# A recommender tower: first table by high and low parts, a reordered first chunk and last chunk

## The edit

The first table is split into its high and low part too, in two pieces ahead of the others, and its lookup uses the parts like the rest; 20 small products run ahead of it. The weights' loads are put between loads of indices. The first gram goes behind the ninth lookup step, the second and third lookup of the second chunk go forward, and ScalarE evicts these three in two halves (new tiles, then old ones). Layer 2's second part stands behind the second half gram and the turned pairs. The last chunk's lookups go forward and its end is reordered. The row buffer `kept` of the last product is gone; PSUM holds it. ScalarE's order follows that of TensorE.

```diff
@@ -83,7 +83,8 @@
 
 LEAD = (0, 2, 6, 12, 20)
 
-SPLIT = list(range(1, NO)) + [0]
+FIRST_PARTS = 2
+WARM_UP = 20
 
...
@@ -249,16 +251,16 @@
             sp.dma_start(w3[:, :], t_["w3"].to_broadcast([P, H2])).then_inc(s_row2, 16)
             load_ids(9)
             load_ids(10)
-            sp.wait_ge(s_low, NO)
+            sp.wait_ge(s_low, split_count(NO - 1))
             sp.sem_inc(s_carrier["sp"], 1)
             load_dense_z(0)
-            sp.dma_start(w1[:, 0:FULL, :], t_["w1"][0:FULL * P, :].rearrange("(k p) n -> p k n", p=P)).then_inc(s_w, 16)
             sp.dma_start(w1[0:ZT[-1][1], FULL, :], t_["w1"][FULL * P:PAIRS, :]).then_inc(s_w, 16)
             sp.dma_start(w1[:, NZ, :], t_["w1"][PAIRS:PAIRS + D, :]).then_inc(s_w, 16)
+            load_ids(11)
+            sp.dma_start(w1[:, 0:FULL, :], t_["w1"][0:FULL * P, :].rearrange("(k p) n -> p k n", p=P)).then_inc(s_w, 16)
+            load_ids(12)
             sp.dma_start(w2[:, :, :], t_["W_top2"].rearrange("(k p) n -> p k n", p=P)).then_inc(s_w, 16)
             load_dense_x(1)
-            for e in range(11, STEP0[2]):
-                load_ids(e)
             for c in range(1, CHUNKS):
...
 
-            def low(n):
-                j = SPLIT[n]
-                dve.wait_ge(s_high, n + 1)
+            def low_first(part):
+                k = slice(part * KT // FIRST_PARTS, (part + 1) * KT // FIRST_PARTS)
+                dve.wait_ge(s_high, part + 1)
+                nc.vector.tensor_tensor(table[:, 0, 1, k, :], raw[0][:, k, :],
+                                        table[:, 0, 0, k, :].bitcast(F32), ALU.subtract).then_inc(s_low, 1)
+
+            def low(j):
+                dve.wait_ge(s_high, split_count(j))
                 nc.vector.tensor_tensor(table[:, j, 1, :, :], raw[j][:, :, :],
...
@@ -345,32 +353,33 @@
                 dve.wait_ge(s_mlp, m * MLP_USES + T1 + t + 1 if m < CHUNKS - 1 else last(t + 1))
                 if n == 0:
                     dve.wait_ge(s_base, 2)
-                else:
-                    dve.wait_ge(s_y, n)
-                dve.sem_inc(s_carrier["dve"], 1)
-                nc.vector.tensor_tensor(kept[:, :], bank[:, 0:H2], bias2[:, :], ALU.max).then_inc(s_kept, 1)
+                    dve.sem_inc(s_carrier["dve"], 1)
+                nc.vector.tensor_tensor(bank[:, 0:H2], bank[:, 0:H2], bias2[:, :], ALU.max).then_inc(s_kept, 1)
                 dve.wait_ge(s_kept, n + 1)
-                nc.vector.tensor_tensor_reduce(kept[:, :], kept[:, :], w3[:, :], 1.0, base[:, :], ALU.mult, ALU.add,
+                nc.vector.tensor_tensor_reduce(bank[:, 0:H2], bank[:, 0:H2], w3[:, :], 1.0, base[:, :], ALU.mult, ALU.add,
                                                y[:, n:n + 1]).then_inc(s_y, 1)
 
             nc.vector.memset(ps_gram[:, :, :], 0.0).then_inc(s_zero, 1)
             dve.wait_ge(s_const, 1)
             nc.vector.tensor_copy(first[:, :], first_i[:, :]).then_inc(s_first, 1)
-            make_units(0)
+            make_units(0, range(0, 4))
+            low_first(0)
+            make_units(0, range(4, 6))
+            low_first(1)
+            make_units(0, range(6, KT))
             for e in range(1, STEP0[1]):
-                for n in range(len(STEPS[e][2])):
-                    low(STEPS[e][2][n] - 1)
+                for j in STEPS[e][2]:
+                    low(j)
                 make_units(e)
-            low(NO - 1)
             dve.wait_ge(s_const, 3)
             dve.sem_inc(s_carrier["dve"], 1)
             make_units(STEP0[1])
             make_units(STEP0[1] + 1)
+            make_units(STEP0[1] + 2)
             pack(0)
-            make_units(STEP0[1] + 2)
-            pack(1)
             make_units(STEP0[1] + 3)
             row_constants()
+            pack(1)
             for c in range(1, CHUNKS - 1):
                 make_units(STEP0[c] + 4)
                 make_units(STEP0[c + 1])
@@ -380,8 +389,8 @@
                 finish((c - 1) * CT, layer2_bank(0))
                 if c + 2 < CHUNKS:
                     make_units(STEP0[c + 1] + 3)
+                pack(c * CT + 1)
                 finish((c - 1) * CT + 1, layer2_bank(1))
-                pack(c * CT + 1)
             pack(TILES - 2)
             finish(TILES - 4, layer2_bank(0))
...
@@ -391,8 +400,12 @@
 
         @block.scalar
         def _(act):
-            def high(n):
-                j = SPLIT[n]
+            def high_first(part):
+                k = slice(part * KT // FIRST_PARTS, (part + 1) * KT // FIRST_PARTS)
+                act.wait_ge(s_raw[0], 16)
...
@@ -414,6 +427,14 @@
                     nc.scalar.copy(xt[:, s:s + CS, a:a + f].rearrange("p s f -> p f s"),
                                    ps_lk[e % LB][:, 0:f * CS].rearrange("p (f s) -> p f s", f=f)).then_inc(s_lk, 1)
 
+            def evac_new(e):
+
+                act.wait_ge(s_unit_used, (e + 1) * KT // USE)
+                nc.scalar.copy(xt[:, CS:N, NG + 1 + STEPS[e][2][0]], ps_lk[e % LB][:, CS:N])
+
+            def evac_old(e):
+                nc.scalar.copy(xt[:, 0:CS, NG + 1 + STEPS[e][2][0]], ps_lk[e % LB][:, 0:CS]).then_inc(s_lk, 1)
...
@@ -546,37 +581,28 @@
             relu1(c - 1, 3)
             evac_group(a + 1, 2)
             evac_zt(a)
-            last_relu1(0, 0)
-            last_relu1(0, 1)
             evac_group(a + 1, 3)
-            last_relu1(0, 2)
-            last_relu1(0, 3)
+            for j in range(T1):
+                last_relu1(0, j)
             evac_zt(a + 1)
             for j in range(T1):
                 last_relu1(1, j)
 
...
-            def lookup_first():
-                pe.wait_ge(s_raw[0], 16)
-                for k in range(KT):
-                    pe.wait_ge(s_unit, k + 1)
-                    m = nc.tensor.matmul(ps_lk[0][:, :], raw[0][:, k, :], onehot[:, k, :].bitcast(F32),
-                                         start=(k == 0), stop=(k == KT - 1))
-                    if k % USE == USE - 1:
-                        m.then_inc(s_unit_used, 1)
-
-            def lookup(e):
+            def warm_up():
+                for _ in range(WARM_UP):
+                    nc.tensor.matmul(ps_zt[:, 0:P], ident[:, :], ident[:, :], start=True, stop=True)
+
+            def lookup(e, ks=range(KT)):
                 c, w, tables = STEPS[e]
-                if e >= LB:
+                if e >= LB and ks[0] == 0:
                     pe.wait_ge(s_lk, e - LB + 1)
-                if c == 0:
-
-                    pe.wait_ge(s_low, tables[-1])
-                elif e == STEP0[2]:
-
-                    pe.wait_ge(s_low, NO)
-                for k in range(KT):
+                if 0 < e < STEP0[1]:
+                    pe.wait_ge(s_low, split_count(tables[-1]))
+                for k in ks:
+                    if e == 0 and k % (KT // FIRST_PARTS) == 0:
+                        pe.wait_ge(s_low, k // (KT // FIRST_PARTS) + 1)
...
@@ -680,7 +706,8 @@
 
 
             pe.wait_ge(s_ident, 2)
-            lookup_first()
+            warm_up()
+            lookup(0)
             turn(0, 0)
             lookup(1)
             lookup(2)
@@ -694,24 +721,24 @@
             turn(1, 0)
             lookup(7)
             e = STEP0[1]
+            lookup(e)
             gram(0, 0)
             turn(1, 1)
-            lookup(e)
+            lookup(e + 1)
             turn(1, 2)
             gram(0, 1)
+            lookup(e + 2, range(0, KT // 2))
             turn(1, 3)
-            lookup(e + 1)
+            lookup(e + 2, range(KT // 2, KT))
             gram(1, 0)
-            lookup(e + 2)
+            turn_pairs(0)
+            turn(2, 0)
             gram(1, 1)
 
 
             for c in range(1, CHUNKS - 1):
                 a, e, f = c * CT, STEP0[c], STEP0[c + 1]
-                turn_pairs(a - 2)
-                if c == 1:
-                    turn(a, 0)
-                else:
+                if c > 1:
                     turn(a, 3)
                 lookup(e + 3)
                 turn_pairs(a - 1)
@@ -721,12 +748,16 @@
                 if c == 1:
                     turn(a, 2)
                     pe.wait_ge(s_cols, 16)
+                    pe.wait_ge(s_base, 2)
                     pe.wait_ge(s_w, 16 * 4)
                 layer1(c - 1, 0)
                 if c == 1:
                     turn(a, 3)
-                gram(a, 0)
-                lookup(f)
+                    lookup(f)
+                    gram(a, 0)
+                else:
+                    gram(a, 0)
+                    lookup(f)
                 turn(a + 1, 0)
                 layer1(c - 1, 1)
                 turn(a + 1, 1)
@@ -739,18 +770,15 @@
                 layer2(c - 1, 0)
                 gram(a + 1, 0)
                 turn(a + 2, 0)
-                if c + 2 < CHUNKS:
-                    lookup(f + 2)
-                    turn(a + 2, 1)
+                lookup(f + 2)
+                turn(a + 2, 1)
+                gram(a + 1, 1)
+                turn(a + 2, 2)
+                turn_pairs(a)
                 layer2(c - 1, 1)
```

(138 more changed lines are left out.)

## What the kernel has to compute

```python
# r_dense_x [2048,128]; ids [2048,26]; 26 tables of 1000 to 125000 rows x 128; all f32
e = stack([tbl_f[ids[:, f]] for f in range(26)], axis=1)       # [2048, 26, 128]
c = concatenate([e, r_dense_x[:, None, :]], axis=1)            # [2048, 27, 128]
z = einsum('bfd,bgd->bfg', c, c)[:, TRIU_I, TRIU_J]            # [2048, 351]
h = concatenate([z, r_dense_x], axis=1)                        # [2048, 479]
h = maximum(h @ W_top1 + b_top1, 0)                            # W_top1 [479, 512]
h = maximum(h @ W_top2 + b_top2, 0)                            # W_top2 [512, 256]
y = h @ W_top3                                                 # W_top3 [256, 1]
```

## The kernel as it stood

| What | Before |
|---|---|
| Time, median of 3 runs | 365.92 us |
| Profiled execution's own time | 367.2 us |
| Its span | 365.5 us |
| TensorE matmul busy | 333.9 us (91%) |
| GpSimd busy | 261.3 us (72%) |
| VectorE busy | 184.6 us (50%) |
| ScalarE busy | 178.6 us (49%) |
| Gathers | 256, mean 1,016 ns, 260.0 us |
| First lookup (16 matmuls) | 9.2 us, mean 741 ns |
| Other lookups (704 matmuls) | 156.3 us, mean 376 ns |
| Granted TensorE clock, 70 to 80 us | 0.66 |
| Granted TensorE clock, 320 to 365.5 us | 1.00 |
| TensorE busy, 260 to 300 us | 39.15 of 40 us |
| TensorE busy, 320 to 340 us | 17.25 of 20 us |

### Its profile

The page is one execution under the profiler, slowest core; times in us unless marked ns, Lnnn a source line. Parts: engine busy times, 40 slices in busy tenths (PEclk is TensorE's granted clock), DMA queues, the critical chain, the costliest instruction groups (busy, mean ns, idle before and its releaser), DMA issues.

```text
span 365.5 us, 12436 instructions
## 1 busy us (share of the span) xinstructions
PE 333.9 (91%) x5536; PEld 274.7 (75%) x5536; DVE 184.6 (50%) x439; ACT 178.6 (49%) x234; POOL 261.3 (72%) x265
## 2 busy tenths in 40 slices
PE   1999889698999999999999999989999999988876
PEld 0488768486887888877887888867888788867675
DVE  3699954535356635465356645564365653321322
ACT  2499731544535834284435835265334835273412
POOL 6778877777777777777777777777777777777200
PEclk9999999879999999999999999999999999999999
DMA  7979493243243333334143333234243212222100
GB/s 233 344 216 250 114 299 105 54 107 95 54 124 82 81 95 95 85 79 124 52 126 86 79 94 98 78 81 115 62 121 92 66 48 73 54 52 60 37 4 3
DMA packets 19657, 37.59 MB, mean 103 GB/s; under 512 B 5557, under 2 KB 8501, under 8 KB 19604
## 3 DMA queue, kind: packets, MB, share of 16 engines
q1 hardware_dynamic: 11412, 20.00, 18.8%
q0 software_dynamic: 8192, 16.79, 17.4%
HBM read 36.77 MB, written 0.01 MB: 101 GB/s over the span
## 4 chain that ended last, share of the span: by engine, by line
POOL 47%; PE 31%; issue 16%; DMA 3%; ACT 2%; DVE 0%; DVEq 0%
POOL rows L276 47%; PE ps_lk L588 10%; PE ps_gram L614 6%; PE ps_mlp L641 3%; PE ps_zt L641 3%; DMA rows<-in_tbl,gather_ids 3%; PE ps_tr L599 3%; PE ps_zt L648 1%; PE ps_mlp L648 1%; PE ps_lk L661 1%; ACT xt L414 1%; DMA gather_ids<-in_ids_gather 1%; PE ps_lk L676 1%; PE ps_tr L676 1%; PE ps_zt L628 0%
## 5 line engine op out<-in xcount | busy, mean ns | idle before, releaser
L276 POOL DMA_INDIRECT rows<-in_tbl,gather_ids x256 | 260.0, 1016 | 78.8 <-issue 76.8
L311 DVE TENSOR_SCALAR onehot<-ids 128x512 fp32r<-128x512 f32 (+1 forms) x328 | 126.1, 440 | 74.1 <-PE ps_lk L588 41.3
L588 PE MATMUL ps_lk<-onehot,table 128*128 128x512 f32 (+1 forms) x704 | 156.3, 376 | 4.7 <-DVE onehot L311 3.6
L588 PEld LDWEIGHTS ps_lk<-onehot,table 128*128 128x128 f32 x704 | 121.3, 192 | 26.7 <-issue 4.0
L424 ACT COPY xt<-ps_tr 128x512 f32<-128x512 f32 x64 | 76.9, 1202 | 107.7 <-PE ps_tr L599 107.6
L614 PEld LDWEIGHTS ps_gram<-xt 128*26 128x26 f32 x4096 | 44.3, 103 | 23.1 <-issue 19.0
L614 PE MATMUL ps_gram<-xt 128*26 128x26 f32 x4096 | 53.7, 192 | 8.3 <-issue 3.9
L325 DVE STREAM_TRANSPOSE zs<-ps_gram 128x832 f32<-128x832 f32 x16 | 16.8, 1050 | 74.2 <-PE ps_gram L614 74.2
L411 ACT COPY xt<-ps_lk 128x512 f32<-128x512 f32 x35 | 42.0, 1235 | 20.5 <-issue 9.8
L599 PE MATMUL ps_tr<-ident,rows 128*128 128x128 f32 x256 | 39.4, 276 | 5.1 <-DMA rows<-in_tbl,gather_ids 3.3
L599 PEld LDWEIGHTS ps_tr<-ident,rows 128*128 128x128 f32 x256 | 30.1, 140 | 12.0 <-issue 5.8
(11 more groups left out here) (55 smaller groups left out, 139.3 us busy)
## 6 DMA issues: line engine op xcount, KB each, us to landing
ids<-in_ids_onehot SPq DMA_DIRECT2D x41, 256.0 KB
rows<-in_tbl,gather_ids POOLq DMA_INDIRECT x256, 3.1
w<-in_tbl SPq DMA_DIRECT2D x6, 512.0 KB, 6.8
zt<-in_tbl SPq DMA_DIRECT2D x3, 512.0 KB, 7.0
dense_x<-in_dense SPq DMA_DIRECT2D x8, 128.0 KB
zt<-in_dense SPq DMA_DIRECT2D x8, 128.0 KB, 2.4
h<-in_tbl SPq DMA_DIRECT2D x1, 512.0 KB, 6.0
w<-in_w SPq DMA_DIRECT2D x1, 512.0 KB
```

The costliest lines, as they stand in the source:

```text
L276: pool.indirect_dma_start(rows[n % ROW_BUFS][:, r, :], None, t_[f"tbl_{GATHERED[r]}"], bass.IndirectOffsetOnAxis(ap=gather_ids[:, n, r:r + ...
L311: nc.vector.tensor_scalar(onehot[:, k, 0:w], ids[e % IDS][:, 0:w].bitcast(F32), float(k), None, ALU.is_equal).then_inc(s_unit, 1)
L588: m = nc.tensor.matmul(ps_lk[e % LB][:, x], table[:, i, part, k, :], onehot[:, k, x], start=(k == 0 and j == 0 and part == 0), stop=(k == ...
```

## Expected

It took GpSimd's gather stream to bound the kernel, with only the end counting: 1.8 - 1.1 + 0.8 + 0.1 = 1.6 us. With 0.3 us for the gap, 365.9 - 1.6 - 0.3 = 364.0 us, 8 times in 10 between 362.3 and 365.9.

## Timing with the edit

Run time stayed within half a per cent, down by 0.33%.

The changed kernel takes 365.65 us, the median of 20 runs, against 366.74 us for 20 runs of the kernel before: 0.9967 of its time, with a 95% interval of 0.9952 to 0.9981, so 1.2 us (0.7 to 1.8) come off. The forecast was that 1.9 us come off, to 364.0 us.

What follows compares the result with a forecast made beforehand.

Steps and rivals of the forecast that it cites:

- The gathers set the pace: GpSimd, slower of two nearly full engines: its 256 gathers wait for almost nothing, last issue at 339.92 us whatever TensorE does.
- The early lead is worth nothing: Early lookups on TensorE: a lead of 6 to 9 us can't start a gather earlier, so it counts for nothing.
- The last rows turned first: Behind the last gather: rows turned ahead of two layer 1 pieces, so the last tile's first half gram starts 1.8 us sooner.
- The pairs' transposes no longer held up by the second layer: Near the end: an earlier relu lets the packed pairs' transposes start without waiting for layer 2, 0.8 us gained.
- The second half gram: Last tile: a layer 1 piece, last1(0, 3), now stands ahead of its second half gram and takes 1.1 us back.
- some tenths more if a gap in the second half of the gram closes: Last tile's second half gram: a possible further gain if its gap closes, 0.3 us taken off the forecast time.
- The forecast's sum of 1.6 us for the end: Behind the last gather: 1.8 - 1.1 + 0.8 + 0.1 = 1.6 us gained, the 0.1 from less of layer 2 standing last.
- The clock as the way to lose: Last chunks: TensorE idles some 3 us for rows, its clock halves, a 3 us step paid twice, 367.2 us; slower: 0.09.

## Looking back

### Why the prediction was right in its direction and wrong in its size

The main cause of what was measured: the reordered end of the last chunk takes 2.4 us off, and the 20 small products ahead of the first lookup take a good part of it back. They shift the places where TensorE passes from one loaded page of 256 instructions to the next, and one such place in the last product per sample (the half gram) becomes a stop of 1.48 us. The end alone, put into the kernel before, gave 363.97 us; the whole change 365.65 us; the whole change without the small products 362.94 us; the kernel before 366.2 to 366.7 us beside them.

**The gathers set the pace: held for the changed kernel, and only until 242 us for the kernel before.** The forecast said that the stream of 256 gathers waits for nothing and that a faster TensorE can't start one earlier. With the products with the low parts left out of five chunks' lookups, 23.6 us less of TensorE's busy time, the changed kernel still took 362.34 us, and TensorE waited 36.2 us for rows. The last gather was issued at 339.92 us before, at 338.56 us after, and between 337.07 and 338.98 us in seven more traces, whatever the early part looked like. But the forecast also called GpSimd the slower of two nearly full engines. In the kernel before TensorE waited for rows for the last time at 242.06 us, and with the end alone reordered at 55.15 us; from there on its own work was the chain to the end. So TensorE and the gathers were about equally slow, and a delay of TensorE reached the end: with the small products alone put into the kernel before, one stop of 3.82 us near 90 us, with 6.8 us at half clock behind it, still made the turn of the last rows 3.1 us late.

**The early lead is worth nothing: nearly, but the reason given is too strong.** The lookup that ran at half clock for 6.78 us behind a wait of 3.18 us takes 3.93 us now, and TensorE's waits for gathered rows grew from 3.3 to 14.3 us. With both without the small products, the full change is 1.0 us below the end alone by the medians (362.94 against 363.97 us) and 0.3 us by the ratios, each with an interval of 0.2 to 0.3%. In their traces the last rows are turned 3.05 us after their last gather's issue with the full change and 4.41 us with the end alone. So the lead bought up to 1.4 us, the part by which TensorE without it was late. In these two executions the clock was at half for 3.4 us each in the last two chunks; with the lead TensorE waited 1.81 us for rows behind that, without it TensorE did not wait at all. One trace each and these times do not settle it closer.

**The last rows turned first: held.** The forecast took 1.8 us for it, the two pieces of layer 1 that no longer stand ahead of the turn. From the last gather's issue to the turn it is 3.83 us for 5.76 us, 1.9 us less; with the end alone reordered it is 4.41 us, 1.4 us less, as TensorE was the later of the two there.

**The pairs' transposes no longer held up by the second layer: held.** They started 355.76 - 354.91 = 0.85 us after the pairs were packed before; now the packing ends at 353.28 + 0.39 = 353.67 us and they start at 353.72 us.

**The second half gram: this step failed.** The forecast took 1.1 us for the layer 1 piece now ahead of it, which held (the second half gram starts 3.24 us after the first for 2.27 us, 1.0 us more). It then spoke of "some tenths more if a gap in the second half of the gram closes" and took 0.3 us off for that. It read the gap, 1.27 us before, as something that could only shrink. It grew to 1.48 us and moved from 43 to 122 of the 128 matmuls. The gap is TensorE waiting for its own instructions: it ends 1.29 us after a 16 KB load of TensorE's instruction queue has landed, and the stops of the other kernels there end 1.29 to 1.60 us after such a load. The forecast does not name the small products and so has them at nothing, without a reason; they are 80 instructions ahead of everything else. Without them the gap was 0.28 us. With as many instructions issued at 330 us instead of at the start it was 1.48 us again, at the same matmul, and the kernel took 366.53 us; in its trace 1.9 us of that were lost ahead of the last rows' turn, beside the stop. With the small products alone in the kernel before it took 373.34 us, 7.0 us more.

What the small products cost in the changed kernel, where the forecast had nothing: by the stops, 1.48 - 0.28 = 1.2 us; by the ratios, (0.9967 - 0.9924) x 366.7 = 1.6 us, with about 1.2 us of uncertainty; by the medians 2.7 us. The forecast's sum of 1.6 us for the end fits what the end does without the gap: the end alone brought 2.4 us (1.7 to 3.3 by its interval), 0.8 us of which is the gap, 0.45 us there for 1.27 us.

**The clock as the way to lose: right kind, another trigger.** The forecast feared waits of some 3 us for gathered rows in the last chunks and a halved clock behind them. In the changed kernel TensorE did wait 2.66 us for rows ahead of the last tile's second group, and the granted clock stayed at 1.00 from 100 us to the end. Without the small products it waited 1.55 us for rows and the clock was at 0.50 from 322.6 to 326.0 us, which was made up before the last rows came. What cost time was a clock that fell at the stops for instructions: with the end put back as before and the rest of the change kept, stops of 1.20 and 2.07 us were followed by 5.8 us at a granted clock of 0.50. That kernel took 370.04 us, 3.7 us over the kernel before with the same order of the end. Without the small products it took 366.03 us, and its clock was at 1.00 from 335 us on.

The Trainium skill, page Runtime: NRT & Kernel Launch, section Instruction fetch mechanics, says that instructions come in 16 KiB blocks of 256, fetched one ahead, at a cost that is mostly hidden. The trace agrees on the block: 44 pieces of 16 KB, and 256 instructions between two stops. It doesn't agree that the cost is hidden here: 1.48 us in the changed kernel, 3.27 us in the kernel with the end put back as before and the small products kept.

### What to carry to other kernels

Where a trace shows TensorE idle for "issue" in a run of very short instructions, count its instructions from one stop to the next. If they are 256, any instruction added or removed ahead of the stop, however harmless in time, moves it, and a reordering has to be timed at more than one offset. Filler that runs in a wait is not free for that. Before a lead is counted as a gain, name the stream that has to start earlier for it: here 256 gathers never waited, and TensorE's waits for rows grew by 11 us. And before a lead is counted as nothing, look for the last place where the engine waited for that stream: in the kernel before it was at 242 us of 365.

### What was not expected of the hardware

- A half gram is 128 matmuls and 128 weight loads in 1.26 us, so it uses up a page of 256 instructions faster than the next one comes. Where two stops follow each other, the load for the second starts 1.10 or 1.12 us after TensorE has gone on behind the first, takes 0.93 to 1.33 us, and TensorE goes on 1.29 to 1.50 us after it has landed: 3.45 us from edge to edge with the 20 products moved to 330 us, 3.73 us in the kernel with the end put back and in the kernel before with the small products added.
- The length of a stop goes with how long TensorE worked on the page before it; this is read from the orders, and the spread between stops at nearly the same edge (0.28, 0.78 and 1.27 us at 34, 42 and 43 matmuls) is left open. With the edge 34 to 66 matmuls into the last half gram that page holds layer 1 pieces too, and the stop is 0.18 to 1.27 us. With the edge at 122 it holds 6 matmuls of layer 1 and the rest is the half gram, and the stop is 1.48 us. With the edge at 2 or 3 there are two stops, 0.93 or 1.20 us and then 1.96 or 2.07 us.
- 80 instructions that end at 8 us cost 7.0 us in the kernel before and 4.0 us in the changed kernel with its end put back. In the kernel before the traces put 3.1 us of a difference of 6.4 us ahead of the turn of the last rows, from a stop near 90 us and the half clock behind that, and 3.3 us behind it.
